# Cross-attention and routed experts: another order of the parts of each step

### What is the reference?

```
x = x + xattn(layernorm(x), ctx)     # softmax(q k^T) v, then @ w_proj.T + b_proj
xn = layernorm(x)
e = argmax(xn @ Wr.T + br)           # one expert per row
x = x + relu(xn @ W1[e].T + b1[e]) @ W2[e].T + b2[e]
```

### Which lines change?

Four places are moved. On TensorE rank and logits go from the end of a step behind the weighing of the next one; the turned rows (`n_turned`) go from ahead of the scores pass to behind it, and the turned context (`o_turned`) from behind the second half of the first layer to ahead of it; in steps without tiles the turning of the maxima goes ahead of the turned queries. On ScalarE the copy of the turned context goes ahead of the second four relus. On VectorE the addition of the residual row goes ahead of five small operations of the choice of experts and the first norm.

```diff
@@ scalar
-                if s.has_tile(0):
-                    relu(s.tile(0), 1, bank_s if s.second_half_apart() else bank_h)
                 if s.has(1):
                     act.wait_ge(o_turned, s.item(1) + 1)
...
+                if s.has_tile(0):
+                    relu(s.tile(0), 1, bank_s if s.second_half_apart() else bank_h)
@@ tensor
                     last.then_inc(pv_done, 1)
+                if s.has(5):
+                    b = s.item(5)
+                    pe.wait_ge(hot_done, b + 1)
+                    if s.has(4):
+                        pe.wait_ge(n_read, s.item(4) + 1)
+                    if s.has(-2):
+                        pe.wait_ge(q_read, s.item(-2) + 1)
+                    pe.matmul(small[:, 0:E], before[:, :], hot[b % 2][:, :], start=True, stop=False)
+                    pe.matmul(small[:, 0:E], ones_bf[:, :], taken[:, :], start=False, stop=True).then_inc(rank_done, 1)
+                if s.has(4):
+                    pe.wait_ge(n_read, s.item(4) + 1)
+                    if s.has(-2):
+                        pe.wait_ge(q_read, s.item(-2) + 1)
+                    for c in range(KC):
+                        last = pe.matmul(small[:, E:2 * E], x2n_t[:, c, :], wr_sb[:, c, :], start=(c == 0), stop=(c == KC - 1))
+                    last.then_inc(logits_done, 1)
                 if s.has_tile(1):
...
                     turn(bank_v, 0, [pv_t[:, g, :] for g in range(4)]).then_inc(back_done, 1)
+                if s.has(-1) and s.banks_of_tiles_free():
+                    turn_max(s)
...
                     second_layer(s.tile(1), 1, e).then_inc(y_done, 1)
-                if s.has(-1):
...
-                    pe.transpose(bank[:, first:first + P], smax[:, :, :].rearrange("p j r -> p (j r)"), ident).then_inc(max_turned, 1)
+                if s.has(-1) and not s.banks_of_tiles_free():
+                    turn_max(s)
+                if s.has(-2):
...
+                    pairings(q_t[b % 4], k_t[b % 4]).then_inc(scores_done, 1)
                 if s.has(3):
...
                     turn(bank, 0, [x2n[:, P * c:P * c + P] for c in range(KC)]).then_inc(n_turned, 1)
-                if s.has(-2):
...
-                    pairings(q_t[b % 4], k_t[b % 4]).then_inc(scores_done, 1)
+                if s.has(1):
+                    b = s.item(1)
+                    pe.wait_ge(o_done, b + 1)
+                    if s.has(-1):
+                        pe.wait_ge(max_added, s.item(-1) + 1)
+                    flat = o_sb[:, :, :].rearrange("p h d -> p (h d)")
+                    turn(bank_o if s.banks_of_tiles_free() else bank_v, 0,
+                         [flat[:, P * c:P * c + P] for c in range(KC)]).then_inc(o_turned, 1)
                 if s.has_tile(0):
                     i = s.tile(0)
...
                         first_layer(i, 1, bank_h)
-                if s.has(1):
...
-                if s.has(4):
...
-                if s.has(3):
...
                 if s.item(4) == NB:
@@ vector
                     dve.bn_aggr(mv1[bw % 2][:, :], st1[:, :]).then_inc(stats1, 1)
+                if n2:
+                    r2 = row[b2_ % 4]
...
+                    dve.tensor_tensor(r2[:, 0:D], bank_m[:, 0:D], xr_sb[b2_ % 2][:, :], ALU.add).then_inc(x2_done, 1)
                 if n4:
                     dve.wait_ge(choice, 3 * b4 + 2)
                     dve.tensor_copy(top_f[:, :], top_at[:, 0:1]).then_inc(choice, 1)
...
-                if n2:
-                    r2 = row[b2_ % 4]
...
```

More of the change, by code:

```diff
@@ L477, in second_layer, with turn_max @@
                 return last
+            def turn_max(s):
+                pe.wait_ge(row_max, s.item(-1) + 1)
+                if s.banks_of_tiles_free():
+                    bank = bank_o
+                    if s.has(2):
+                        pe.wait_ge(o_read, s.item(2) + 1)
+                else:
+                    bank = bank_v
+                    pe.wait_ge(o_done, s.item(1) + 1)
+                pe.transpose(bank[:, 384:384 + P], smax[:, :, :].rearrange("p j r -> p (j r)"), ident).then_inc(max_turned, 1)
             def step(s):
@@ L545, in step @@
                     second_layer(s.tile(1), 1, e).then_inc(y_done, 1)
-                if s.has(-1):
[L547 to L554, removed]
-                    pe.transpose(bank[:, first:first + P], smax[:, :, :].rearrange("p j r -> p (j r)"), ident).then_inc(max_turned, 1)
+                if s.has(-1) and not s.banks_of_tiles_free():
+                    turn_max(s)
+                if s.has(-2):
+                    b = s.item(-2)
+                    if s.has(0):
+                        pe.wait_ge(exp_done, s.item(0) + 1)
+                    elif s.has(-1):
+                        pe.wait_ge(row_max, s.item(-1) + 1)
+                    pe.wait_ge(q_read, b + 1)
+                    pe.wait_ge(k_in[b % 4], 16 * (b // 4 + 1))
+                    pairings(q_t[b % 4], k_t[b % 4]).then_inc(scores_done, 1)
                 if s.has(3):
@@ L586, in step @@
                         first_layer(i, 1, bank_h)
-                if s.has(1):
[L588 to L594, removed]
-                if s.has(4):
-                    b = s.item(4)
-                    pe.wait_ge(hot_done, b + 1)
-                    if s.has(3):
[L599 to L610, removed]
                 if s.item(4) == NB:
@@ L717, in step @@
                     dve.bn_aggr(mv1[bw % 2][:, :], st1[:, :]).then_inc(stats1, 1)
+                if n2:
+                    r2 = row[b2_ % 4]
+                    dve.wait_ge(proj_done, b2_ + 1)
+                    dve.wait_ge(xr_in[b2_ % 2], 16 * (b2_ // 2 + 1))
+                    if b2_ >= 4:
+                        dve.wait_ge(row_out[b2_ % 4], 16 * (b2_ // 4))
+                    dve.tensor_tensor(r2[:, 0:D], bank_m[:, 0:D], xr_sb[b2_ % 2][:, :], ALU.add).then_inc(x2_done, 1)
                 if n4:
```

### Where does the old version spend its time?

One profiled execution on the slowest core, in us unless ns is written; L12 is line 12 of the kernel. 1 busy time (PEld: TensorE's weight loads), 2 busy tenths in 40 slices (PEclk: granted clock), 3 DMA queues, 4 the chain that ended last, 5 costly groups with the idle time before them and its releaser, 6 DMA issues.

```text
span 564.0 us, 16280 instructions
## 1 busy us (share of the span) xinstructions
PE 505.9 (90%) x5791; PEld 446.9 (79%) x5791; DVE 290.4 (51%) x1392; ACT 250.6 (44%) x576; POOL 130.5 (23%) x245
## 2 busy tenths in 40 slices
PE   1678889988899999999999999998999999999993
PEld 0566777776788888888888888887999999999992
DVE  5557877788755554555544555343444444433210
ACT  2246666666545554544454444533333333333330
POOL 3102333333222222222222222222221111111111
PEclk9999999999999999999999999998999999999998
DMA  4555566659724444444444433333457555555500
GB/s 107 150 177 165 173 191 188 180 195 299 259 91 147 155 152 152 153 152 152 144 142 143 144 123 124 117 124 105 163 181 246 199 181 179 183 182 182 176 1 0
DMA packets 38014, 88.54 MB, mean 157 GB/s; under 512 B 5677, under 2 KB 24624, under 8 KB 32816
## 3 DMA queue, kind: packets, MB, share of 16 engines
q1 hardware_dynamic: 32976, 77.85, 43.1%
q0 software_dynamic: 3408, 8.66, 4.0%
q10 hardware_dynamic: 1552, 1.00, 0.6%
HBM read 77.58 MB, written 10.82 MB: 157 GB/s over the span
## 4 chain that ended last, share of the span: by engine, by line
PE 80%; DVE 9%; ACT 6%; issue 3%; DMA 1%; ACTq 0%; POOL 0%; DVEq 0%; POOLq 0%
PE second L476 25%; PE hidden L466 18%; PE scores L458 13%; PE scores L466 7%; DVE smax L817 7%; PE mixed L518 5%; ACT hid L389 4%; PE mixed L450 3%; PE weighed L490 3%; PE weighed L450 2%; PE mixed L516 1%; DVE row L739 1%; DMA b_sb<-in_b_cols 1%; ACT o_t L428 1%; ACT p_t L408 1%
## 5 line engine op out<-in xcount | busy, mean ns | idle before, releaser
L476 PE MATMUL second<-w_sb,hid 128*128 x624 | 150.1, 384 | 3.0 <-ACT t_nt L434 1.7
L476 PEld LDWEIGHTS second<-w_sb,hid 128*128 128x128 f32 x624 | 113.1, 191 | 20.0 <-issue 7.6
L389 ACT ACTIVATE hid<-hidden,b_now 128x128 f32<-128x128 f32 x220 | 62.9, 369 | 127.8 <-PE hidden L466 124.3
L466 PE MATMUL hidden<-t_nt,w_now 128*128 128x128 f32 x880 | 108.6, 277 | 0.0
L466 PEld LDWEIGHTS hidden<-t_nt,w_now 128*128 128x128 f32 x880 | 104.2, 192 | 2.8
L350 POOL DMA_INDIRECT out<-t_out,t_id x39 | 39.5, 1014 | 188.5 <-DVE t_id L813 188.5
L817 DVE TENSOR_REDUCE smax<-scores 128x16 f32<-128x2048 f32 x32 | 73.3, 2291 | 16.5 <-PE scores L458 16.5
L408 ACT ACTIVATE p_t<-scores 128x2048 f32<-128x2048 f32 x32 | 60.1, 1879 | 38.7 <-PE scores L458 38.7
L739 DVE TENSOR_TENSOR row<-mixed,xr_sb 128x256 f32<-128x256 f32 x32 | 13.6, 425 | 96.5 <-PE mixed L518 96.5
L364 POOL DMA_INDIRECT routed<-row,spot_i x32 | 32.9, 1029 | 85.0 <-DVE spot_i L705 85.0
L458 PEld LDWEIGHTS scores<-q_t,k_t 32*128 32x128 f32 x1024 | 32.8, 190 | 22.5 <-issue 22.5
(11 more groups left out here) (109 smaller groups left out, 669.4 us busy)
## 6 DMA issues: line engine op xcount, KB each, us to landing
w_now<-in_w_rows SPq DMA_DIRECT2D x39, 1024.0 KB, 5.4
k_t<-in_ctx_heads SPq DMA_DIRECT2D x32, 256.0 KB, 3.0
w_sb<-in_w_chunks SPq DMA_DIRECT2D x16, 512.0 KB, 5.0
t_in<-routed SPq DMA_DIRECT2D x39, 136.0 KB, 2.1
v_one<-in_ctx_rows SPq DMA_DIRECT2D x32, 136.0 KB
x_sb<-in_x SPq DMA_DIRECT2D x32, 128.0 KB, 2.3
xr_sb<-in_x SPq DMA_DIRECT2D x32, 128.0 KB
b_sb<-in_b SPq DMA_DIRECT2D x1, 1024.0 KB, 8.1
```

What stands on the lines that cost most here:

```text
L389: act.activation(hid[i % 2][:, n, :], src[:, c, :], ACT.Relu, bias=b1_now[i % 2][:, n:n + 1]).then_inc(hid_read, 1)
L466: last = pe.matmul(bank[:, c, :], w1_now[i % 3][:, k, f:f + P], t_nt[i % 2][:, k, :], start=(k == 0), stop=(k == KC - 1))
L476: last = pe.matmul(bank_y[:, 0:D], hid[i % 2][:, n, :], w2, start=(n == 0), stop=(n == FC - 1))
```

### How fast was the old version?

| | |
|---|---|
| time, median of 3 runs | 565.48 us (564.66 to 566.49) |
| profiled execution | 565.83 us, span 564.0 us |
| TensorE matmul busy | 505.9 us (90%) |
| VectorE, ScalarE, GpSimd busy | 290.4, 250.6, 130.5 us |

### What was predicted before the run?

The prediction took TensorE to bound the kernel and summed 565.5 - 11.8 (the weighing's wait for the context's copy) - 0.2 = 553.5 us, range 550 to 558.

### Did it help?

Change in run time: -1.1%.

The changed kernel takes 558.66 us (median; 557.46 to 563.06) against 565.48 us. By the means of nine runs of each kernel the ratio is 0.9894 with a 95% interval of 0.9879 to 0.9908, so it is 1.06% faster; the medians alone give 1.2%, as one run of the changed kernel took 563.06 us. The forecast was 553.5 us with a range of 550 to 558. The direction holds; the gain by the medians is 6.8 us where 12.0 were forecast, and the time lies outside the range.

The account below looks back on a forecast made before the run.

Parts of the forecast that it names:

- the late copy of the context behind the relus: Shared attention and expert steps: the weighing starts 0.74 us late; earlier turning and copying saves 16 x 0.74 = 11.8 us.
- its slack in these steps: VectorE, shared steps: five moved operations delay later work about 0.5 us, inside a 0.69 us wait ahead of adding the maxima.
- the second layer's wait for ScalarE's copy of the turned tile: Shared steps: possible replacement wait, expected none, as the relus end about 0.3 us before TensorE finishes weighing, rank and logits.
- the sum: Whole kernel: 565.5 - 11.8 - 0.2 = 553.5 us.
- way to the other side: Moved operations exceed slack, 0.5 us in sixteen early steps; late tile copy takes back 0.7 us later: about 568 us; slower 0.03.
- the steps without tiles: First sixteen steps: TensorE's path about 0.25 us shorter, VectorE's chain limits; loop near 7.4 us, up to 1 us gained in all.

### Why the prediction missed the size

**The main cause.** The change made the kernel 6.8 us faster (565.48 to 558.66), in the main from two sources. TensorE's new order shortened each step without tiles from 7.43 to 7.13 us, 3.0 us over ten of them. In the steps that hold both attention and a tile, the wait of the weighing for the copied context (11.7 us) went, and 9.5 us came back at once as a new wait of the second layer, so that such a step fell from 14.80 to 14.51 us only, 4.2 us in all. The new wait is a register load in series behind a semaphore: ScalarE finishes the second four relus (1.14 us), then copies the turned tile (0.40 us), and only when that copy is seen does TensorE load the tile's expert, 0.95 us to the first weights. With the load put ahead of that wait, and nothing else, the changed kernel took 547.76 us and TensorE had no idle time in 60 us of this stretch. With the tile's copy moved ahead of the relus instead it took 547.56 us.

**Right: what stood in the way and that it would go.** The forecast named the late copy of the context behind the relus and said that turning and copying it earlier removes the wait. It did: the copy ended 1.46 us ahead of the weighing in a step of the trace. With the earlier turning and copy alone on the kernel before, the time was 561.91 us against 566.04 beside it, and a step with both attention and a tile took 14.52 us. That the operations moved on VectorE would fit into its slack in these steps held too: with the addition of the residual row put back, such a step took 14.52 us.

**Wrong: that nothing would replace it.** The forecast named the second layer's wait for ScalarE's copy of the turned tile as what might replace it, and put it at nothing, since that copy ends about 0.3 us before TensorE is through the weighing, rank and logits. That margin was right: 0.36 us in the trace of the changed kernel (255.66 against 256.02). The step that failed is taking the end of a wait for the start of the work. Behind the wait the program loads a register, and the margin of 0.36 us stood against 0.95 us. That left 0.60 us of idle in each of sixteen steps, and 16 x 0.60 = 9.6 us is the term that the sum lacked. The forecast's way to the other side had this copy take back 0.7 us a step, which is near to what happened; its 568 us, though, do not follow from its own terms, which come to about 573 us (565.5 + 16 x 0.5 - 11.8 + 16 x 0.7).

The sum with that term, 11.8 - 9.6 = 2.2 us, is still below the 4.2 us measured for the stretch of these steps (from the 19th maximum that VectorE takes over a sequence's scores to the last addition of the 17th tile). Idle time undercounts a wait here, as without it TensorE starts its next work a little before the end that the profile gives to the work ahead (252.47 against 252.62 with the load ahead). Counted from start to start, the weighing came 0.85 us earlier behind the turning of the tile (1.16 us behind it before, 244.08 to 245.24; 0.31 us after, 254.05 to 254.36), and the load cost 0.75 us from the logits to the second layer (1.19 us with it in the way, 255.43 to 256.62; 0.44 us with the load ahead, 252.03 to 252.47). With the load ahead the stretch falls by 16.9 us (242.99 to 226.09), more than the 11.8 us forecast for it. About 0.2 us of gain in each step lies in neither place and was not taken apart.

The trace of before held a bound on the price: there, too, 1.10 us passed from the end of that copy to the second layer's weights, but the weighing, itself late by 0.74 us, lay over it. A delay that hides behind the wait one removes shows up when the wait is gone.

**Wrong in size: the steps without tiles.** The forecast set a path of TensorE shorter by 0.25 us against three small VectorE operations of 0.35 us, with 0.40 us of slack, and kept the step near 7.4 us; all three sizes were off. TensorE's stretch from the addition of the residual row to the next scores pass became 1.13 us in place of 1.46, a gain of 0.33 us. The three operations cost only 0.20 us, as they overlap: the first starts 0.34 us behind the addition's start, before the 0.42 us of the addition are over, and the second 0.06 us behind the first, though each takes 0.14 us (1.82 us in place of 1.62 from that addition to the adding of the maxima). The slack was 0.47 us: from the start of that adding to the maximum were 1.07 us before, and 0.60 us where the scores are there in time. So 0.47 - 0.20 = 0.27 us could be gained, near the 0.30 us measured. That made 3.0 us over ten steps where at most 1 us was expected over all sixteen. With the addition put back the steps took 7.10 us, so VectorE's part of the change gained nothing there. What left TensorE's stretch, by the traces, is the turning of the maxima, which now runs ahead of the turned queries, and the turned rows, which went behind the scores pass; rank and logits stand in that stretch in neither kernel. How the gain splits between the two was not tried.

**Missed: the steps where the tiles set in.** From the 15th to the 19th of the 32 maxima the choice of experts joins VectorE's chain, and with the addition ahead of it two more operations fall behind the addition. These steps took 34.14 us in place of 33.53; with the addition back 31.85. So the moved addition costs 2.3 us there, and TensorE's order gives back 1.7 us of it (33.53 - 31.85). In the traces the stretch behind it, too, is 1.0 us shorter with the addition back (238.83 to 237.83), for the most part at its end; why was not looked into.

In the trace of the changed kernel TensorE turned the tile by 254.43 us, and ScalarE copied it at 255.26, behind four relus that had been ordered ahead of it. The Trainium skill (PSUM — Partial Sum Buffer, section "Engine vs sequencer instructions") says that ScalarE's queue is strictly first in, first out. The trace agrees.

### What carries over to other kernels?

Before a wait is counted as saved, follow the engine's program from that point to its next real work, and add what stands between the next semaphore and the first instruction that counts: a register load behind a semaphore is serial, and ahead of it is free here. In the trace, measure from the end of the releasing instruction to the start of the released one, also where no idle time shows, because a wait that is about to go may be what hides that time. And an order that lets one engine's small operations cross a dependence is cheap in the plain steps (7.13 us a step against 7.10 with the operations in their old order) and dear where another chain joins them (2.3 us over four steps).

### What did the runs show of the hardware that was not expected?

- A register load of TensorE between a semaphore and weights that depend on it took 0.91 to 0.95 us from the end of the releasing copy (0.95 in the changed kernel, 0.91 with the context's part alone), more than twice the copy it waits for (0.40 us). With the load ahead of the semaphore the weights came 0.17 us behind the copy, so that some 0.75 us are the load's own (an estimate, from the difference).
- The start of the kernel is not the same in each run. In the first steps the 32 matmuls of a scores pass take 2.09 us, later 1.17. In the changed kernel the fourth pass was already at 1.17 us (start 29.22 us); with the load put ahead, an edit that acts only with the first tile, that pass and the next one (start 33.83 us) still took 2.09 us. VectorE's 5th maximum then started at 46.29 us in place of 44.40, and at 46.25 with the addition of the residual row put back. The granted clock shows 1.00 from 26 to 38 us with the load put ahead, where the last two slow passes stand; with the tile's copy moved ahead it shows 0.50 from 26 to 30 us, where a pass took 2.09 us too (start 28.54 us). Why the faster passes begin earlier or later was not tried. It is why the stretches above are compared from the 5th maximum on.
